# The product of decayed scores and values, as three fp32r passes of high and low parts

### What does this kernel compute?

```python
scores = jnp.einsum('bhnid,bhnjd->bhnij', qc, kc)
decay = jnp.where(causal, jnp.exp(G[..., :, None] - G[..., None, :]), 0.0)
y_intra = jnp.einsum('bhnij,bhnjd->bhnid', scores * decay, xc)      # this product changes
y_inter = jnp.einsum('bhnid,bhnde->bhnie', qc * jnp.exp(G)[..., None], prev)
y = (y_intra + y_inter)
y = y / rms * gnorm_w
y = y * (gate * jax.nn.sigmoid(gate))
return y.reshape(B, L, H * D) @ Wo.T
```

### What does the change do?

The product takes three passes, high by high, high by low and low by high, of fp32r tiles. ScalarE writes the high parts of the decayed scores (dh) and of the values (vh), VectorE the low parts (dl, vl). The tile dec is released to the mask by dh and dl instead of by the product.

```diff
+        vh = [sb(f"vh{i}", UNIT, F32R) for i in range(2)]
+        vl = [sb(f"vl{i}", UNIT, F32R) for i in range(2)]
+        dh = sb("dh", 512, F32R)
+        dl = sb("dl", 512, F32R)
...
             def keys(u, usb, n):
...
-                pe.wait_ge(a_v, after(u - 1))
+                pe.wait_ge(a_v, after(u - 1)); pe.wait_ge(v_vl, after(u - 1))
...
             def attention(t, s, k, u):
-                pe.wait_ge(v_sf, after(t))
+                pe.wait_ge(a_dh, after(t)); pe.wait_ge(v_dl, after(t))
                 if s % CU == 0:
-                    pe.wait_ge(a_v, after(u))
+                    pe.wait_ge(a_vh, after(u)); pe.wait_ge(v_vl, after(u))
                 pe.wait_ge(v_yg, after(t - 1))
-                intra = mm(pY[:, :], chunk(v32, s), dec[:, :], True, s == 0)
+                intra = mm3(pY[:, :], chunk(vh, s), chunk(vl, s), dh[:, :], dl[:, :], True, s == 0)
...
             def values(u, usb, t, k):
...
+                f(vh[usb][:, :], pK[:, :], ACT.Copy).then_inc(a_vh, 1)
                 f(v32[usb][:, :], pK[:, :], ACT.Copy).then_inc(a_v, 1)
+
+            def scores_hi(t):
+                act.wait_ge(v_sf, after(t)); act.wait_ge(pe_y, after(t - 1))
+                f(dh[:, :], dec[:, :], ACT.Copy).then_inc(a_dh, 1)
...
+                    scores_hi(t)
                     if not (first and s == 0):
                         y_hi(t - 1)
                     y_square(t)
...
+            def values_lo(u, usb, t):
+                dve.wait_ge(a_vh, after(u)); dve.wait_ge(a_v, after(u)); dve.wait_ge(pe_y, after(t))
+                minus(vl[usb][:, :], pK[:, :], vh[usb][:, :]).then_inc(v_vl, 1)
+
+            def scores_lo(t):
+                dve.wait_ge(a_dh, after(t)); dve.wait_ge(v_sf, after(t)); dve.wait_ge(pe_y, after(t - 1))
+                minus(dl[:, :], dec[:, :], dh[:, :]).then_inc(v_dl, 1)
...
                     decayed_scores(t, s)
                     if not (first and s == 0):
                         gated(t - 1)
+                    scores_lo(t)
                     if look:
                         rope(t + CU, usb)
...
                         accumulate(t - 1, (s - 1) % CH, first)
+                    if look and h == 3:
+                        values_lo(U + s // CU + 1, usb, t - CU)
                     for k, m in new:
                         w_lo(N + m, SLOT[m], k, gnc[:, 0:1] if m < WO else None)
...
             def mask(c, par, T):
...
-                pool.wait_ge(pe_y, after(c - 1))
+                pool.wait_ge(a_dh, after(c - 1)); pool.wait_ge(v_dl, after(c - 1))
```

More of the change, by code:

```diff
@@ L216, in build @@
             sem("pe_" + n) for n in pe_names]
-        act_names = ("w_hi", "expg", "decay", "ysq", "ysq_hi", "vT", "v32", "kn", "ln_ss", "rms", "y_hi",
+        act_names = ("w_hi", "expg", "decay", "ysq", "ysq_hi", "vT", "v32", "v_hi", "s_hi", "kn", "ln_ss", "rms", "y_hi",
                      "exp_gate", "ln_gate", "sigm")
-        (a_wh, a_eg, a_dec, a_y2, a_y2h, a_vT, a_v, a_kn, a_ln, a_r, a_yh, a_e, a_u, a_sg) = act_sems = [
+        (a_wh, a_eg, a_dec, a_y2, a_y2h, a_vT, a_v, a_vh, a_dh, a_kn, a_ln, a_r, a_yh, a_e, a_u, a_sg) = act_sems = [
             sem("act_" + n) for n in act_names]
         dve_names = ("scal", "negg", "s_decayed", "weighted", "rope", "w_lo", "acc", "krope", "state",
-                     "ysq_lo", "ygated", "gclamp")
-        (v_scal, v_neg, v_sf, v_vs, v_rope, v_wl, v_acc, v_kr, v_st, v_y2l, v_yg, v_gc) = dve_sems = [
+                     "ysq_lo", "ygated", "gclamp", "v_lo", "s_lo")
+        (v_scal, v_neg, v_sf, v_vs, v_rope, v_wl, v_acc, v_kr, v_st, v_y2l, v_yg, v_gc, v_vl, v_dl) = dve_sems = [
             sem("dve_" + n) for n in dve_names]
@@ L1295, in _ @@
                 gate_clamp(P0 + 3)
+                values_lo(b * UNITS, 0, P0 - 1)
                 steps(b, 0, True, False)
```

### What did one profiled run look like?

One profiled execution on the slowest core, in us unless ns is written; L12 is line 12 of the kernel. 1 busy time (PEld: TensorE's weight loads), 2 busy tenths in 40 slices (PEclk: granted clock), 3 DMA queues, 4 the chain that ended last, 5 costly groups with the idle time before them and its releaser, 6 DMA issues. The chain is left out here.

```text
span 2058.1 us, 28538 instructions
## 1 busy us (share of the span) xinstructions
PE 1891.1 (92%) x8076; PEld 1413.2 (69%) x8076; DVE 1316.1 (64%) x2458; ACT 1082.7 (53%) x2134; POOL 1092.2 (53%) x850
## 2 busy tenths in 40 slices
PE   5899999999999999999668899999999999999995
PEld 4667777777777777776456677777777777777763
DVE  4557666666666666666655566666666666676665
ACT  4445655555555555545344555565555555555542
POOL 1246555555555555565512555556556555555554
PEclk9999999999999999999879999999999999999998
DMA  4211121201111111110342211112111211111103
GB/s 162 82 57 47 52 62 36 66 33 64 36 63 44 60 47 51 56 41 21 131 142 75 62 47 52 57 45 62 42 56 31 76 36 61 46 51 56 41 22 121
DMA packets 67786, 123.03 MB, mean 60 GB/s; under 512 B 8640, under 2 KB 9664, under 8 KB 67712
## 3 DMA queue, kind: packets, MB, share of 16 engines
q1 hardware_dynamic: 66144, 116.93, 17.9%
q0 software_dynamic: 1568, 5.24, 0.7%
HBM read 113.49 MB, written 8.65 MB: 59 GB/s over the span
## 5 line engine op out<-in xcount | busy, mean ns | idle before, releaser
L1337 POOL TENSOR_TENSOR yw<-yw,s 128x512 f32<-128x512 f32 x128 | 164.7, 1287 | 548.4 <-ACT yw L735 548.4
L735 ACT ACTIVATE dec<-dec,ahead 128x128 f32<-128x128 f32 x512 | 163.9, 391 | 230.2 <-POOL dec L1317 230.2
L1323 POOL TENSOR_TENSOR q<-tq,tr 128x512 f32<-128x512 f32 x128 | 220.6, 1724 | 85.3 <-DVE tr L1026 80.7
L436 PE MATMUL pQ<-xh,wh 128*128 128x512 f32 x512 | 250.4, 489 | 0.0
L735 ACT ACTIVATE yw<-pY 128x512 f32<-128x512 f32 x128 | 76.7, 600 | 307.7 <-PE pY L436 283.1
L992 DVE TENSOR_TENSOR wl<-raw,wh 128x512 fp32r<-128x512 f32 x168 | 118.4, 739 | 180.8 <-ACT wh L735 180.5
L436 PE MATMUL pO<-wh,yh 128*128 128x512 f32 x512 | 205.6, 401 | 11.9 <-POOL yl L1342 11.1
L1342 POOL TENSOR_TENSOR yl<-yw,yh 128x512 fp32r<-128x512 f32 x128 | 165.8, 1295 | 93.9 <-ACT yh L735 93.9
L436 PE MATMUL pG<-xh,wh 128*128 128x512 f32 x512 | 215.3, 420 | 0.0
L436 PE MATMUL pO<-wl,yh 128*128 128x512 f32 x512 | 204.2, 399 | 0.0
L436 PE MATMUL pO<-wh,yl 128*128 128x512 f32 x512 | 204.1, 399 | 0.0
(11 more groups left out here) (192 smaller groups left out, 4304.7 us busy)
## 6 DMA issues: line engine op xcount, KB each, us to landing
raw<-wstream SPq DMA_DIRECT2D x224, 256.0 KB, 2.8
gb<-decay_rows SPq DMA_DIRECT2D x128, 256.0 KB, 3.3
acc<-x SPq DMA_DIRECT2D x16, 256.0 KB, 7.4
q<-gate_layer SPq DMA_DIRECT2D x16, 256.0 KB, 4.2
s<-x SPq DMA_DIRECT2D x16, 256.0 KB, 4.4
out<-q POOLq DMA_DIRECT2D x16, 256.0 KB, 2.7
s<-lora_a SPq DMA_DIRECT2D x2, 1024.0 KB, 10.6
q<-lora_b SPq DMA_DIRECT2D x2, 1024.0 KB, 13.2
```

Of the source, the lines that this page charges most:

```text
L436: return nc.tensor.matmul(o, l, r, start=start, stop=stop)
L735: return nc.scalar.activation(o, i, func, **kw)
L1323: tt(q_v[:, par, h, :], tq[:, :], tr[:, :], ALU.add).then_inc(g_q, 1)
L1337: tt(heads(yw[:, :]), heads(yw[:, :]), chunk_of(s_v, s), ALU.mult).then_inc(g_t, 1)
```

### What were the times without the change?

| | before |
|---|---|
| median of three runs | 2063.05 us |
| profiled execution, own time | 2059.93 us |
| span of that execution | 2058.1 us |
| TensorE busy | 1891.1 us (92%) |
| VectorE busy | 1316.1 us (64%) |
| ScalarE busy | 1082.7 us (53%) |
| GpSimd busy | 1092.2 us (53%) |
| mean granted TensorE clock | 0.982 |
| 220 to 900 us: TensorE busy | 656.93 of 680 us |
| ScalarE fp32r copy of 128x512 (yh) | 632 ns, 128 times |
| VectorE subtraction of 128x512 (wl) | 739 ns, 168 times |
| product pY<-dec,v (two instructions) | 136.2 us in 256 instructions |

### Faster or slower?

Change in run time: +4.8%.

The changed kernel took 2163.38 us (median of four runs, 2157.91 to 2163.83) against 2062.43 us for the kernel before in the same comparison (2059.35 to 2065.94): a ratio of 1.0483, 95% interval 1.0459 to 1.0507. It is 101 us slower, and the forecast range ended at 2116 us.

A forecast was written before the change was run, and what follows sets the result against it. TensorE was taken to bound the changed stage, busy 657 of 680 us. Terms +14, +4, +16, +8 and -5 summed to +37 us, taken as +29: 2092 us, between 2066 and 2116; chance of slower by over 0.2% 0.82.

The forecast's parts named there:

- +0.83 us: Sixth to seventh product: net +0.48 us where TensorE already waits, plus half of 0.7 us from the step before.
- +1.18 us: Second to third product: net +0.48 us where TensorE already waits, plus 0.7 us from the step before.
- The small saving on TensorE: Three fp32r passes replace the fp32 product: 0.17 us saved per step, kept in only some 30 steps, -5 us.
- The subtraction was sized at about 0.7 us: VectorE's added subtraction per step, queued behind the gated product and before the rotation; the product waits for it.
- the products that already waited: Product starts later, net +0.48 us: about 30 steps with a look-ahead, +14 us, and 8 closing ones, +4.
- the step ahead of them: One step earlier, rotation, key rotation and sl delayed: 16 times 0.7 and 14 times perhaps half, +16 us.
- Delays overlap: Sum of +37 us taken as +29, as delays overlap and releasing the masked tile earlier gives some back.
- The values' low part, +8 us: After each half's fourth step, v's copy and subtraction delay the weights' low parts: net +0.28 us in 30 steps.
- The rival that was named: Queue absorbs the subtraction; 90 steps save 0.17 us, 40 lose 0.3: 2060 us; chances faster 0.10, within 0.2% 0.08.
- The masked tile released earlier: Earlier release of the masked tile gives some time back; part of the cut from +37 to +29 us.

### Why the direction was right and the size wrong

The main cause of the 101 us is one VectorE instruction per step, the subtraction that writes the low part of the decayed scores. Without it, with the third pass reading the high part again and all else of the change in place, the kernel took 2066.65 us instead of 2163.38 us, against 2058.3 us for the kernel before on that chip.

What the prediction had right:
- That the kernel becomes slower, since the product waits for the subtraction where TensorE already waited. Between the sixth and the seventh product of a group of eight steps the change was forecast at +0.83 us (0.48 at the product, half of 0.7 from the step before) and measured +0.85 (13.94 to 14.79 us). The same sum for the second to the third product, +1.18 us, missed: that stretch grew by 1.88 us (15.85 to 17.73), so the hit is one of two.
- The small saving on TensorE: 0.17 us per step forecast from 0.86 us of fp32 against three passes 0.23 us apart; a step that never waits became 0.06 to 0.14 us shorter. The Trainium skill, "FP8 and Floating Point Precision", section "TensorE Precision Notes", gives true fp32 four passes; this trace agrees roughly, with 0.86 us against 0.23 us for one pass.

Where it failed:
- **The subtraction was sized at about 0.7 us.** It took 0.846 us in the mean and up to 1.17 us beside GpSimd's work, just where the product waits: at 619.84 us it started beside a GpSimd product that ended at 620.44, and took 1.16 us. Both its operands lie in SBUF. With one of them taken from PSUM it took 0.689 us in the mean and never over 0.693, and the kernel 2131.8 us. So some 30 of the 101 us hang on this: 20 us are the subtraction's own time, and some 11 us come through the clock (an estimate: 7 stretches at half clock fewer, 1.6 us each). The Trainium skill, "SBUF — State Buffer", section "SBUF: two separate sides", says that VectorE instructions with two SBUF inputs and GpSimd instructions that read SBUF take one shared port pair in turn, the later one blocked until the earlier ends. The trace agrees nearly: the subtraction ended 0.56 us after the GpSimd product, and takes 0.69 us alone. The price was there to be read before the change: sl<-yw,sh, the same subtraction, stood on the page with a mean of 1008 ns.
- **The steps in which TensorE did not wait.** Delays were charged to the products that already waited, to the step ahead of them and to the product after the values' transposition. The stretch from the first to the second product of a group had no wait and 0.92 us of slack; no delay of its own was charged to it, and it grew by 0.88 us (14.07 to 14.95). From the first to the third product the forecast was thus +1.18 us and the growth 2.76 us. The stretch from the last product to the first of the next group was given +0.28 us and grew by 0.93. In one group of eight steps the forecast terms come to +2.2 us against 6.2 measured: 1.6 of the 4.0 us missing lie between the first and the third product, 0.8 in the two stretches that follow a fourth step, and 1.6 in the clock (below). The rotation that starts later comes back by way of GpSimd's sum and mask, ScalarE's decay, sigmoid and normalisation, as a later gated product in the next step, where the next subtraction is added. With the subtraction kept in the queue but not waited for by TensorE, the kernel still took 2119.4 us, 53 us more than without it.
- **The loop has more than one way round.** With the unread subtraction placed behind the query rotation the kernel took 2104.4 us: 15 us back, and 38 us left, part of it now from the key rotation behind it (the stretch from the sixth to the seventh product took 15.63 us, against 14.31 with the unread subtraction ahead of the rotation). These two places show that VectorE's queue has little room both before and behind the query rotation; others were not tried.
- **The clock was taken as given.** With single waits of 1.95 and 2.13 us in a group of the first batch and of 2.75 us in one of the second, TensorE's granted clock, 1.00 throughout these groups before, fell to half (1.2 GHz) once or twice in each; where the stretch fell into a step without waits it cost 1.6 us, once in each of the 14 full groups (the last group of each batch is shorter and not counted). With eight useless passes filling 1.8 us of these waits the kernel took 2144.9 us, 18 us less. In the kernel before, a single wait of 1.80 to 1.84 us in each of these groups had left the clock at 1.00. That is no safe length: without the subtraction, waits of 1.80 to 1.83 us at the same product were followed by half clock in 4 of the 14 groups and not in the others (the sum of squares ahead of it waited 1.75 us there, against 0.95 us before).
- **"Delays overlap", the cut from +37 to +29 us.** This is 8 of the 71 us by which the forecast missed; the terms themselves were too small already. What was measured is not to be added either. The direct wait (44 us) and the place in the queue (53 us) are the two steps from the changed kernel by way of the unread subtraction to the kernel without it. The stretching beside GpSimd (some 30 us) and the clock (18 us) were found by taking one thing each from the changed kernel; they are shares of the same 101 us, not further ones.
- **The values' low part, +8 us.** With this subtraction taken out the kernel took 2164.2 us: nothing. The steps behind it did get longer, by 0.40 and 0.93 us, but from the scores' subtraction: without that one, and with both of the values' added instructions in place, they took 12.50 and 11.72 us, less than the 12.68 and 11.83 us before.

The rival that was named, a queue that absorbs the subtraction and a time of 2060 us, is refuted by the measured 2163.38 us, and even with no subtraction of the scores at all the kernel took 2066.65 us. The masked tile released earlier brought nothing that can be seen: GpSimd had waited only 4.8 us for the product there.

The kernel without the subtraction is 8 us slower than the one before. Ten of its 14 full groups take 113.3 us or less, about as before (113.4): the stretch from the second to the third product is 0.65 us longer, the others the same or shorter. The other four take 114.8 to 114.9 us, with a stretch of 1.6 us more that the half clock explains; that is 6 of the 8 us. What is longer in that stretch is TensorE's wait for VectorE's part of the sum of squares, 1.75 us against 0.95. VectorE works there without a pause from the gated product up to this part, while ScalarE's part of the same sum is ready 3.9 us before VectorE comes to it: VectorE's queue ends the wait (first the kernel before, then the one without the subtraction; start and length in us, and in brackets the wait). Whether ScalarE's two added copies make that stretch of the queue start later was not tried.

```profile
375.29 0.47 PE L436 MATMUL pZ<-sh,ones_r 128*128 128x512 f32 x1 [0.95 <-DVE sl L992]
```

```profile
367.28 0.68 DVE L1034 TENSOR_TENSOR tq<-pQ,cosT 128x512 f32<-128x512 f32 x1
...
370.00 0.59 ACT L739 ACTIVATE sh<-pY 128x512 fp32r<-128x512 f32 x1
...
374.50 0.69 DVE L1002 TENSOR_TENSOR sl<-yw,sh 128x512 fp32r<-128x512 f32 x1
...
375.33 0.47 PE L440 MATMUL pZ<-sh,ones_r 128*128 128x512 f32 x1 [1.75 <-DVE sl L1002]
```

### What carries over to other kernels?

Before trading passes of a bound engine for work elsewhere, look at each added instruction as an entry in its engine's queue: follow what stands behind it round to the same point in the next step, and add it there, too, against the slack of every step and not only against the waits that exist. Price an elementwise instruction with two SBUF operands by what its like takes beside GpSimd in the same trace, and where it can, let it read one operand from PSUM. A wait of about 2 us on TensorE can cost nearly as much again through the clock (here 1.6 us), and then even useless passes can pay. Where a change moves such waits, count the stretches at half clock in all repetitions of the loop, not in one.

### What did the runs show of the hardware?

- A VectorE subtraction of 128x512 takes 0.69 us with both operands in SBUF and GpSimd idle (two of 128), up to 1.17 us with GpSimd at work, and 0.69 us at most, beside GpSimd too, with one operand in PSUM.
- 240 additional TensorE passes of 0.23 us (8 in each of 30 steps, 55 us of work) made the kernel 18 us faster, as the granted clock rose from 0.958 to 0.972.
- Waits of 1.8 us at the same product left the granted clock at 1.00 in all 14 full groups of the kernel before, and were followed by half clock in 4 of 14 in the kernel without the scores' subtraction. While it was at half, passes started 0.43 us apart instead of 0.23.
